# All cube products as 64x64 tiles, in the order narrow, second, first

**Profile.** One profiled execution on the slowest core, in us unless ns is written; L12 is line 12 of the kernel. 1 busy time (PEld: TensorE's weight loads), 2 busy tenths in 40 slices (PEclk: granted clock), 3 DMA queues, 4 the chain that ended last, 5 costly groups with the idle time before them and its releaser, 6 DMA issues.

```text
span 136.8 us, 5309 instructions
## 1 busy us (share of the span) xinstructions
PE 131.0 (96%) x2384; PEld 100.6 (74%) x2384; DVE 64.6 (47%) x126; ACT 56.6 (41%) x95; POOL 36.5 (27%) x77
## 2 busy tenths in 40 slices
PE   6999999997999899999999999999999999999992
PEld 5743344456998896435888888899899988888881
DVE  0760960009799902994299920099998000000000
ACT  3056667764998965000002000189979810000011
POOL 8999000005475767000000000037640000000000
PEclk9999999999999999999999999999999999999999
DMA  3999898893899999849999355021110098345002
GB/s 115 361 384 333 234 240 224 243 319 113 251 392 294 290 298 380 312 129 357 337 376 429 96 151 198 0 81 55 55 41 0 0 177 206 77 145 200 5 0 79
DMA packets 19003, 27.29 MB, mean 199 GB/s; under 512 B 2160, under 2 KB 12144, under 8 KB 18672
## 3 DMA queue, kind: packets, MB, share of 16 engines
q1 hardware_dynamic: 16096, 24.38, 56.6%
q0 software_dynamic: 2048, 2.10, 5.3%
q10 hardware_dynamic: 848, 0.66, 1.4%
HBM read 16.65 MB, written 10.49 MB: 198 GB/s over the span
## 4 chain that ended last, share of the span: by engine, by line
PE 93%; DMA 3%; issue 1%; ACT 1%; POOL 0%; ACTq 0%; POOLq 0%
PE t_ps L720 21%; PE t_ps L676 11%; PE t_ps L687 11%; PE t_ps L728 10%; PE te_ps L702 5%; PE t_ps L603 4%; PE t_ps L652 4%; PE t_ps L628 4%; PE t_ps L636 4%; PE t_ps L611 4%; DMA d_flip<-te 3%; PE t_ps L743 3%; PE t_ps L739 3%; PE t_ps L657 2%; PE te_ps L619 1%; PE te_ps L611 1%
## 5 line engine op out<-in xcount | busy, mean ns | idle before, releaser
L349 POOL DMA_DIRECT2D xb<-x_dims x64 | 32.0, 506 | 63.8 <-PE t_ps L689 63.6
L720 PE MATMUL t_ps<-t,v 128*128 128x256 f32 x128 | 28.2, 381 | 0.0
L720 PEld LDWEIGHTS t_ps<-t,v 128*128 128x128 f32 x128 | 24.2, 190 | 4.1 <-issue 0.8
L415 DVE TENSOR_TENSOR z<-x 128x384 f32<-128x384 f32 x16 | 9.1, 566 | 25.7 <-PE t_ps L676 20.9
L434 DVE TENSOR_TENSOR z<-x 128x1024 f32<-128x1024 f32 x16 | 19.7, 1233 | 0.7 <-PE t_ps L689 0.7
L676 PE MATMUL t_ps<-xb,z 64*64 64x64 f32 x1024 | 18.6, 221 | 0.9 <-issue 0.9
L676 PEld LDWEIGHTS t_ps<-xb,z 64*64 64x64 f32 x1024 | 16.6, 134 | 3.1 <-issue 1.6
L512 ACT ACTIVATE t<-t_ps 128x1024 f32<-128x1024 f32 x16 | 16.4, 1025 | 5.3 <-PE t_ps L676 5.2
L687 PE MATMUL t_ps<-xb,z 128*64 128x64 f32 x256 | 18.3, 225 | 0.0
L689 PE MATMUL t_ps<-xb,z 128*64 128x64 f32 x256 | 18.3, 225 | 0.0
L687 PEld LDWEIGHTS t_ps<-xb,z 128*64 128x64 f32 x256 | 16.1, 138 | 1.3
(11 more groups left out here) (68 smaller groups left out, 130.1 us busy)
## 6 DMA issues: line engine op xcount, KB each, us to landing
d_te<-te SPq DMA_DIRECT2D x4, 768.0 KB, 9.9
w_sb<-w SPq DMA_DIRECT2D x8, 256.0 KB, 6.1
x<-x_dims SPq DMA_DIRECT2D x4, 512.0 KB, 8.3
xb<-x_dims POOLq DMA_DIRECT2D x64, 32.0 KB, 4.9
v<-d_row SPq DMA_DIRECT2D x4, 512.0 KB, 5.8
d_row<-te SPq DMA_DIRECT2D x4, 256.0 KB, 3.9
d_flip<-te SPq DMA_DIRECT2D x4, 256.0 KB, 3.9
d_row<-flip SPq DMA_DIRECT2D x2, 512.0 KB, 12.3
```

The lines of the kernel that those rows point to most:

```text
L349: pool.dma_start(xb[r][rows, b, :, :].rearrange("p g f -> p (g f)"), x_dims[rows, cols])\
L720: pe.matmul(cube, v1[:, h, :], t1[:, h, :], start=(h == 0), stop=False)
```

**Timings so far.**

| what | before |
|---|---|
| median of 3 runs | 139.04 us |
| the profiled execution, its time | 138.62 us |
| its span | 136.8 us |
| TensorE matmuls, busy | 131.0 us (96%) |
| weight loads (overlapped) | 100.6 us |
| VectorE busy | 64.6 us |
| ScalarE busy | 56.6 us |
| GpSimd busy | 36.5 us |
| share of TensorE in the chain that ended last | 93% |

**Reference program.**

```python
def ref(inputs, W0, W1):          # inputs (512, 32, 32), W0 (1024, 128), W1 (4096, 128)
    x = inputs
    res = []
    for W in (W0, W1):
        prev = x.shape[1]
        z = jnp.einsum('bhd,bmd->bhmd', inputs, x).reshape(b, n * prev, k)
        x = jnp.einsum('bpd,pj->bjd', z, W)
        res.append(x)
    return jnp.sum(jnp.concatenate(res, axis=1), axis=-1)     # (512, 256), float32
```

**Modification.** The second tile is cut into 64x64 pieces like the others: four matmuls of 32 columns for each of the 8 steps in place of two of 64 columns, with their results in two banks. `xb` holds two batches in place of four and is loaded with 3 transfers a group in place of 4; the order of half the batches on the host changes with it. The order in a group is narrow, second, first, and ScalarE copies in that order. The second tile's results have one pair of banks in place of two single ones. The staging of weights moves out of `t1` and `te` into `v1` and `flip1`, and the copies of the first group wait no longer for the stores of the stage. The first warm-up is 3 large matmuls and 44 small ones in place of 6 large ones. The staged parts are split 10, 10, 6 over the loop's turn in place of 6, 6, 14. For chunk 1 the second sums come ahead of the first.

```diff
@@ -40,14 +40,15 @@
 STAGED = ACROSS + PIECES
 ACROSS_ORDER = (0, 1, 4, 5, 2, 3, 6, 7)
 NATURAL1, NATURAL2 = PIECES, PIECES // 2
-WARM = 6
+WARM = 3
+SHORT_WARM = 44
 HJ = FIELDS * J
 ROW_B = QUAD_B // 2
 ROW_SETS = SIDE_B // ROW_B
-PARTS = (0, 0, 6, 12, STAGED)
-
-
-def k81_kernel(nc, x_dims, w0_turned, w0_rows, w1, out):
+PARTS = (0, 0, 10, 20, STAGED)
+
+
+def k90_kernel(nc, x_dims, w0_turned, w0_rows, w1, out):
     with ExitStack() as ctx:
         def sb(name, shape, dt=F32):
             return ctx.enter_context(nc.sbuf_tensor(name, shape, dt))
@@ -57,7 +58,7 @@
 
         x = sb("x", [P, OCTS * OCT, FIELDS])
         xe = [sb(f"xe{r}", [P, OCT, X_COLS]) for r in range(2)]
-        xb = [sb(f"xb{r}", [P, GROUP_B, OCT, FIELDS]) for r in range(RING)]
+        xb = [sb(f"xb{r}", [P, 2, OCT, FIELDS]) for r in range(RING)]
         z1 = [sb(f"z1_{r}", [P, OCT, P]) for r in range(2)]
         z2 = [sb(f"z2_{r}", [P, OCT, P]) for r in range(2)]
 
@@ -69,9 +70,9 @@
         v2 = sb("v2", [P, HALF, J])
         flip1 = sb("flip1", [P, FIELDS, J])
         flip2 = sb("flip2", [P, HALF, J])
-        near_stage = t1[:, 0:2 * PIECES, :].rearrange("p (s h) n -> p s (h n)", s=PIECES)
+        near_stage = v1[:, :, :].rearrange("p (s h) n -> p s (h n)", s=PIECES)
         extra_stage = v2[:, 0:HALF // 2, :].rearrange("p (s h) n -> p s (h n)", s=EXTRA_ROUNDS)
-        far_stage = te[:, :, :].rearrange("p (s h) n -> p s (h n)", s=PIECES)
+        far_stage = flip1[:, :, :].rearrange("p (s h) n -> p s (h n)", s=PIECES)
         across_stage = flip2[:, :, :].rearrange("p (s h) n -> p s (h n)", s=PIECES // 2)
         across_flip_stage = gram[:, :, :, :].rearrange("p c k b -> p (c k) b")\
             .rearrange("p (s h) n -> p s (h n)", s=PIECES // 2)
@@ -91,14 +92,16 @@
         out_sb = sb("out_sb", [P, 2, CHUNK_B])
 
         t1_ps = [ctx.enter_context(nc.psum_tensor(f"t1_ps{k}", [P, 2, 512], F32)) for k in range(2)]
-        t2_ps = [ctx.enter_context(nc.psum_tensor(f"t2_ps{k}", [P, 512], F32)) for k in range(2)]
+        t2_ps = ctx.enter_context(nc.psum_tensor("t2_ps", [P, 2, 512], F32))
         te_ps = ctx.enter_context(nc.psum_tensor("te_ps", [P, 2, 512], F32))
-        t1_banks = [t1_ps[k][:, row, :] for k in range(2) for row in range(2)]
+        t1_banks = [[t1_ps[k][:, row, :] for row in range(2)] for k in range(2)]
+        t2_banks = [t2_ps[:, row, :] for row in range(2)]
         te_banks = [te_ps[:, row, :] for row in range(2)]
-        cube_ps = t1_ps[1][:, 0, :]
-        square_ps = [t1_ps[1][:, row, :] for row in range(2)]
-        staged_ps = te_banks + t1_banks + [t2_ps[0][:, :], t2_ps[1][:, :]]
-        natural_ps = [t1_banks[0], t1_banks[1], t2_ps[0][:, :], t1_banks[3]] + te_banks + [t2_ps[1][:, :]]
+        cube_ps = t1_banks[0][0]
+        square_ps = t1_banks[0]
+        staged_ps = t1_banks[1] + te_banks + t2_banks + t1_banks[0]
+        TE_SLOTS, T2_SLOTS, T1_SLOTS = (2, 3), (4, 5), ((6, 7), (0, 1))
+        natural_ps = t1_banks[0][1:] + te_banks + t2_banks + t1_banks[1]
 
         d_row1 = nc.dram_tensor("d_row1", (P, FIELDS, J), F32, kind="Internal").ap()
         d_flip1 = nc.dram_tensor("d_flip1", (FIELDS, P, J), F32, kind="Internal").ap()
@@ -156,8 +159,9 @@
 
 
         CROSS_OPS = (1, 3, 5, 6)
+        XB_LOADS = 3
         NEAR_STORES, EXTRA_STORES, GRAM_LOADS = 8, 4, 8
-        T1_CREDIT, T2_CREDIT, TE_CREDIT, ACC_CREDIT = 2, 2, 1, 1
+        T2_CREDIT, ACC_CREDIT = 1, 1
         LATER = (CHUNK_OCTS, CHUNK_OCTS + 1)
 
         def gram_pieces(side):
...
@@ -337,17 +341,16 @@
                 pool.memset(w_cross[:, own, own], 0.0).then_inc(w_cross_cleared, 1)
             for r in range(RING):
                 pool.memset(xb[r][:, :, :, :], 0.0).then_inc(xb_cleared, 1)
+
             for o in range(OCTS):
-                r = o % RING
-                cols = slice(o * OCT * FIELDS, (o + 1) * OCT * FIELDS)
                 if o < RING:
                     pool.wait_ge(xb_cleared, o + 1)
                 else:
-                    pool.wait_ge(t2_done, o - RING + 1)
-                for b in range(GROUP_B):
-                    rows = slice(b * DIMS, (b + 1) * DIMS)
-                    pool.dma_start(xb[r][rows, b, :, :].rearrange("p g f -> p (g f)"), x_dims[rows, cols])\
-                        .then_inc(xb_loaded[r], 16)
+                    pool.wait_ge(t1_done, o - RING + 1)
+                cols = slice(o * OCT * FIELDS, (o + 1) * OCT * FIELDS)
+                for rows, b in ((slice(0, 32), 0), (slice(32, 96), 1), (slice(96, 128), 0)):
+                    pool.dma_start(xb[o % RING][rows, b, :, :].rearrange("p g f -> p (g f)"), x_dims[rows, cols])\
+                        .then_inc(xb_loaded[o % RING], 16)
 
         @block.vector
         def _(dve):
@@ -507,22 +510,18 @@
             def copy_t1(o):
                 at = (o % CHUNK_OCTS) * OCT_B
                 act.wait_ge(t1_done, o + 1)
-                if o == 0:
-                    act.wait_ge(near_stored, 16 * NEAR_STORES)
                 act.activation(t1[:, :, at:at + OCT_B].rearrange("p h (r b) -> p r h b", r=2),
                                t1_ps[o % 2][:, :, :].rearrange("p r (b h) -> p r h b", h=FIELDS), ACT.Copy).then_inc(t1_free, 1)
 
             def copy_t2(o):
                 at = (o % CHUNK_OCTS) * OCT_B
                 act.wait_ge(t2_done, o + 1)
-                act.activation(t2[:, :, at:at + OCT_B], t2_ps[o % 2][:, :].rearrange("p (b s) -> p s b", s=HALF), ACT.Copy)\
-                    .then_inc(t2_free, 1)
+                act.activation(t2[:, :, at:at + OCT_B].rearrange("p s (r b) -> p r s b", r=2),
+                               t2_ps[:, :, 0:256].rearrange("p r (b s) -> p r s b", s=HALF), ACT.Copy).then_inc(t2_free, 1)
 
             def copy_te(o):
                 at = (o % CHUNK_OCTS) * QUAD_B
                 act.wait_ge(te_done, o + 1)
-                if o == 0:
-                    act.wait_ge(far_stored, 16 * PIECES)
                 act.activation(te[:, :, at:at + QUAD_B].rearrange("p h (r b) -> p r h b", r=2),
                                te_ps[:, :, 0:256].rearrange("p r (b h) -> p r h b", h=FIELDS),
                                ACT.Copy).then_inc(te_free, 1)
@@ -555,15 +554,15 @@
                     act.wait_ge(t_used, c)
                     act.wait_ge(te_stored, 32 * c)
                     copy_acc(c - 1)
-                copy_t1(o)
                 copy_te(o)
                 copy_t2(o)
+                copy_t1(o)
                 if o + 2 < OCTS and o + 2 not in LATER:
                     copy_x(o + 2)
                 if o + 1 == CHUNK_OCTS:
                     for later in LATER:
                         last = copy_x(later)
-                    last.then_inc(te_free, 1)
+                    last.then_inc(t2_free, 1)
             load_gram(CHUNKS - 1)
             copy_acc(CHUNKS - 1)
 
...
@@ -601,6 +598,10 @@
                 pe.wait_ge(zeros_made, 1)
                 for n in range(WARM):
                     pe.matmul(cube_ps[:, 0:CHUNK_B], zeros[:, 0:P], zeros[:, 0:CHUNK_B], start=True, stop=True)
+                for n in range(SHORT_WARM):
+                    row, col = n % 4 // 2 * 64, n % 2 * 64
+                    pe.matmul(square_ps[row // 64][col:col + 64, 0:32], zeros[row:row + 64, 0:64], zeros[row:row + 64, 0:32],
+                              start=True, stop=True, tile_position=(row, col))
 
             def near_product(k):
                 if k == 0:
@@ -659,50 +660,48 @@
                     pe.matmul(bank[64:128, :], w_pairs2[:, 64:128], w1_piece(k), start=True, stop=True,
                               tile_position=(0, 64)).then_inc(natural_done, 1)
 
-            def first_tile(k, rounds, loads, frees, emptied):
+            def narrow_tile(k, rounds, loads, frees):
                 r = k % 2
                 pe.reg_add(rounds, rounds, 1)
                 pe.reg_add(frees, frees, 1)
-                staged_out(2 + 2 * r, 3 + 2 * r)
+                staged_out(*TE_SLOTS)
                 pe.wait_ge(xb_loaded[k], loads)
                 pe.wait_ge(products_made, rounds)
-                if k == 1:
+                pe.wait_ge(t2_free, frees)
+                for i in range(QUAD):
+                    for row in range(2):
+                        rows = slice(row * 64, row * 64 + 64)
+                        for side in range(2):
+                            g = side * QUAD + i
+                            last = pe.matmul(te_ps[side * 64:side * 64 + X_COLS, row, i * 64:(i + 1) * 64], xe[r][rows, g, :],
+                                             xb[k][rows, :, g, :], start=True, stop=True, tile_position=(row * 64, side * 64))
+                last.then_inc(te_done, 1)
+
+            def second_tile(k):
+                r = k % 2
+                staged_out(*T2_SLOTS)
+                for g in range(OCT):
+                    for row in range(2):
+                        rows = slice(row * 64, row * 64 + 64)
```

(72 more changed lines are left out.)

**Predicted.** TensorE was taken to bound the kernel (busy 131.0 of 136.8 us), though barely inside the cube loops. First loop 0.8, second loop 0.4 and warm-up 0.2 came off 139.04, giving 137.6 us, range 136.0 to 139.3.

**Effect.** Change in run time: +7.0%.

The changed kernel takes 149.66 us (median of 4 runs, 147.98 to 150.76) against 139.08 us: a ratio of 1.0702, 95% interval 1.0635 to 1.077. The forecast was 137.6 us. The profiled execution took 150.06 us, with a span of 147.8 us against 136.8.

A forecast was written before the change was run, and what follows sets the result against it.

The forecast's parts named there:

- The second tile: In each group of both cube loops: about 1.1 us drops to about 0.6 at best, making a group 2.2 us.
- the shorter warm-up: At the start: it may begin the weight stage up to 0.3 us sooner; 0.2 us in the sum.
- The clock: At the first weight products: small warm-ups leave it low; part of a slower case of about 140.5 us, no separate size.
- The strongest other way: Whole kernel: groups wait 0.15 us each, 16 times, low clock, slots' load no earlier; about 140.5 us; slower given 0.12.
- The second loop: Second loop of cube products: 20.7 us against 21.3, at most 0.6 won, or a loss of 0.2.
- Between the loops: At the last sums: TensorE some 2 us earlier, but the slots' load lets about 0.8 through; the rest becomes a wait.

**Why the prediction was wrong.**

The prediction was 137.6 us, faster by 1%; the kernel takes 149.66, slower by 7%.

- **The main cause was not in it: where the code stands.** It held that the shorter warm-up might start the weight stage up to 0.3 us sooner, as the weights have to arrive anyway (0.2 in the sum). The stage starts 6.9 us later (13.53 against 6.60), after 7.4 us in which TensorE does nothing. The 44 small warm-ups and the longer cube code push the first weight products from instruction 304 to 531 (a count from the program, with a matmul as four), and the loop's first turn jumps there over the first group's cubes. That branch lasts 6.3 us and ends 1.4 us after a transfer of code is through; the branch over the same group took 0.3 us before. Moving the code of the kernel before to the same depth by 60 small warm-ups in place of 3 of its 6 large ones, with no cube touched, gave 146.78 against 139.36 us and a wait of 6.0 us; moving the weight products of the changed kernel ahead of the jump, and nothing else, took the wait away and gave 144.68. A longer warm-up with the code left in place (6 large and 44 small) kept a wait of 6.2 us and 150.28. The Trainium skill, "Runtime: NRT & Kernel Launch", section "Instruction fetch mechanics", tells of such a wait behind a branch; the trace agrees with the 6.3 us.
- **The clock was a side remark and was worth 2.6 us.** The strongest other way named it, inside a sum of 140.5. The first weight stage took 9.72 us against 7.11, at a granted clock of 0.72 on average, 0.5 (1.2 GHz) at its start: TensorE had stood idle before it, and the clock fell within that stretch, at 8.69 us. Nor is the warm-up of 3 large and 44 small matmuls dependable. In the changed kernel the clock came up during it, at 5.28 us. With the weight products ahead of the jump the same warm-up ran at half speed to its end (2.57 us for the small ones, not 1.97), and so did the first products, 0.86 us an entry and not 0.43, until 13.14 us. After 6 large and 44 small ones they ran at full speed. With the wait gone the runs spread from 142.09 to 146.77 us; that the clock makes this spread is likely and not shown, as only one of these runs was profiled.
- **The second tile was mis-sized.** From 1.1 us it was to drop to 0.6 with half the columns; it took 0.91. There are twice the entries, 64, and they start 14 ns apart; the first tile, with 64 entries of twice the columns, took 1.00 us, 16 ns apart. The three tiles of a group came to 2.50 us (0.59, 0.91 and 1.00) and not 2.2.
- **The second loop went the other way.** It was put 0.6 us shorter at best and 0.2 longer at worst, and became 1.3 us longer. The prediction saw that the first tile frees the products' buffer and now stands last, but it added the pieces once and not round the ring: products (2.82), issue, three tiles (2.56) make 5.65 to 5.85 us for two groups, where VectorE alone needs 5.44. In the kernel with the wait at the start gone and the long warm-up, putting the first tile first again, with its copies in that order, made the loop 20.9 us in place of 22.4 and the kernel 143.00 in place of 144.91 us. Not all of the 1.9 us is the loop: the stage also started 0.7 us sooner there.
- **Between the loops the mechanism was right, the size was not.** It held that quicker groups would gain some 2 us in the first loop, and that all but 0.8 of it would come back as a wait for loads ahead of the last sums. The first loop got 0.6 us shorter and all of it came back: the load of the slots was issued at 88.01 in place of 78.96, 9.05 us later with the whole start, the sums waited 0.46 us for the gram, and the stretch between the loops grew by 0.8.

By parts, from the two traces: start 6.9, clock 2.6, first loop -0.6, between the loops 0.8, second loop 1.3; 11.0 us of span.

With the weight products first, the long warm-up and the old order of tiles, the kernel is still slower than before, 143.00 against 139.62 us. Its profile has the first product at 8.80 us (2.2 later than before) and a wait of 1.8 us ahead of the first cube, again with a long branch, of 3.9 us. Its first loop takes 21.0 us in place of 23.05, and the stretch between the loops 37.3 in place of 35.45. So the change does gain 2.0 us in the first loop, 1.03 of it the wait for the store that is gone, and the stretch between the loops takes back nearly all of it.

Left open: why the code's transfer starts only 2.1 to 3.7 us after the branch is taken, in the runs with the early wait; holding the loads of x and xb back brought its start from 10.6 to 9.8 us.

**What to carry to other kernels.**

Count instructions where a loop's first turn jumps over code: ask how far down the target stands and whether it is in place when the branch is taken, and look for a wait put down to "issue" with a long branch in it and a code transfer near its end. Where a loop starts can be worth much (with fewer small warm-ups ahead of it this kernel took 160 to 164 us), but padding moves everything behind it; put the work that must run first ahead of the jump. A long branch costs nothing while the engine has work queued. When a tile order changes, sum the whole ring from a buffer's release through the engine that refills it and back to the release.

**What was not expected of the hardware.**

- Code is loaded in pieces of 0.016 MB. A jump past a border near instruction 450 (as counted here) left TensorE idle for 5.7 to 7.4 us at the start of the program, while running on into the same block cost 1.84. The branch itself lasted 4.6 to 6.3 us.
- A long branch ended 1.4 to 1.5 us after the end of the transfer of its code, in each of six traces. In the kernel before, one of 3.1 us cost nothing, as TensorE had products queued.
- A loop of 1,745 instructions (counted so) ran its second pass with no transfer of code when it began at 199, and with 7 in 25 us when it began at 35. The kernel with the second took 14 us longer (164.13 against 149.66 us), though its early wait was gone; one wait behind the loop was 10.2 us.
- 64 entries of 32 columns in 64x64 tiles took 0.91 us, and 64 entries of 64 columns 1.00 us.
- With the same warm-up of 3 large and 44 small matmuls the clock came up during it in one run, at 5.28 us, and in another only among the weight products behind it, at 13.14 us.
